# Mask matmuls ahead of the score matmuls in a scores unit of an attention and experts block

### What is the reference?

```python
q = (x @ Wq.T + bq).reshape(B, T, H, D)
k = (x @ Wk.T + bk).reshape(B, T, H, D)
scores = jnp.einsum('bqhd,bkhd->bhqk', q, k) * attn_scale[0]
scores = jnp.where(mask[None, None], -jnp.inf, scores)
attn = jax.nn.softmax(scores, axis=-1)
out = jnp.einsum('bhqk,bkhd->bqhd', attn, v).reshape(B, T, C)
...
x = x + _layernorm(attention(_layernorm(x)))
x = x + _layernorm(ffn(_layernorm(x)))
```

### Which lines change?

In a scores unit the mask matmuls are issued first, with `start=True`, over the first 128 columns of each head; the score matmuls accumulate onto them over the full width and carry `stop=True`. The wait for a group's queries and keys moves from ahead of the unit to between the two. Both kinds of matmul skip a check of accumulation groups by the language.

```diff
                 if not (isinstance(b, int) and b == 0 and g == 0 and u < 2):
                     pe.wait_ge(maxes_done, n6 - 1)
-                if u == 0:
-                    pe.wait_ge(kq_in[g], b * (16 * GROUP_DMAS) + 16 * GROUP_DMAS)
...
                 for bank, js in zip(banks, heads_of):
-                    nc.tensor.matmul(bank[:, :, 0:width], qd[0:ROWS, g, P * t:P * t + P],
-                                     km[0:ROWS, g, js[0]:js[-1] + 1, P * t:T], start=True, stop=False)
+                    nc.tensor.matmul(bank[:, :, 0:P], ident_bf[:, :],
+                                     mask_bf[:, :].unsqueeze(1).broadcast_to([P, len(js), P]),
+                                     start=True, stop=False, skip_group_check=True)
+                if u == 0:
+                    pe.wait_ge(kq_in[g], b * (16 * GROUP_DMAS) + 16 * GROUP_DMAS)
                 for bank, js in zip(banks, heads_of):
-                    last = nc.tensor.matmul(bank[:, :, 0:P], ident_bf[:, :],
-                                            mask_bf[:, :].unsqueeze(1).broadcast_to([P, len(js), P]),
-                                            start=False, stop=True)
+                    last = nc.tensor.matmul(bank[:, :, 0:width], qd[0:ROWS, g, P * t:P * t + P],
+                                            km[0:ROWS, g, js[0]:js[-1] + 1, P * t:T],
+                                            start=False, stop=True, skip_group_check=True)
                 last.then_inc(scores_ready, 1)
```

### What does the profiler show before the change?

The page is one execution under the profiler, slowest core; times in us unless marked ns, Lnnn a source line. Parts: engine busy times, 40 slices in busy tenths (PEclk is TensorE's granted clock), DMA queues, the critical chain, the costliest instruction groups (busy, mean ns, idle before and its releaser), DMA issues.

```text
span 647.5 us, 12361 instructions
## 1 busy us (share of the span) xinstructions
PE 590.2 (91%) x3624; PEld 383.9 (59%) x3624; DVE 469.6 (73%) x941; ACT 362.6 (56%) x649; POOL 306.4 (47%) x449
## 2 busy tenths in 40 slices
PE   3588999999999999999999999878998879999993
PEld 2254556556556556655655656445876568888882
DVE  3776666876867867877877777894697987667764
ACT  3056676666656665665765756645546345555551
POOL 5713444534533632642552553543474435556653
PEclk9999999999989989999999999959999979999997
DMA  8320210220220220221221223000102011011001
GB/s 271 94 37 18 53 30 19 54 61 16 53 61 7 57 40 26 52 41 36 49 43 38 48 43 105 2 26 8 32 2 82 1 49 27 24 49 49 6 10 32
DMA packets 20717, 28.33 MB, mean 44 GB/s; under 512 B 4273, under 2 KB 9041, under 8 KB 20561
## 3 DMA queue, kind: packets, MB, share of 16 engines
q1 hardware_dynamic: 20688, 28.00, 17.8%
HBM read 9.11 MB, written 6.29 MB: 24 GB/s over the span
## 4 chain that ended last, share of the span: by engine, by line
PE 63%; DVE 18%; POOL 6%; issue 5%; ACT 5%; DMA 1%; SPq 0%; DVEq 0%; ACTq 0%; POOLq 0%
PE ps_b L473 11%; PE ps_o L489 10%; PE ps_a L440 9%; DVE negmax L961 4%; PE ps_a L400 4%; PE ps_a L402 4%; PE ps_a L401 4%; PE ps_a L443 4%; DVE after L923 3%; PE ps_m L499 2%; DVE bst L913 2%; PE ps_o L400 2%; PE ps_o L401 2%; PE ps_o L402 2%; POOL rstd L1274 2%
## 5 line engine op out<-in xcount | busy, mean ns | idle before, releaser
L768 ACT ACTIVATE pt<-ps_b 128x512 f32<-128x512 f32 (+1 forms) x352 | 190.9, 558 | 127.8 <-PE ps_b L473 123.5
L961 DVE TENSOR_REDUCE negmax<-ps_a 128x2 f32<-128x1024 f32 (+2 forms) x192 | 196.9, 1041 | 47.3 <-PE ps_a L443 45.3
L473 PE MATMUL ps_b<-qd,km 104*128 104x256 f32 (+3 forms) x512 | 169.7, 391 | 5.4 <-ACT pt L768 4.1
L1397 POOL TENSOR_TENSOR km<-pt,km 128x512 fp32r<-128x512 f32 x72 | 93.3, 1295 | 87.9 <-ACT km L859 86.9
L473 PEld LDWEIGHTS ps_b<-qd,km 104*128 104x128 f32 x512 | 85.8, 196 | 74.9 <-ACT pt L768 37.2
L440 PE MATMUL ps_a<-km,qd 96*128 96x512 f32 (+1 forms) x352 | 116.3, 405 | 14.0 <-DMA km<-qk_split 7.3
L1297 POOL TENSOR_SCALAR_AFFINE_SELECT pt<-pt 64x512 f32<-64x512 f32 x128 | 88.4, 691 | 76.5 <-ACT pt L768 56.3
L489 PE MATMUL ps_o<-pt,vaug 128*32 128x512 f32 (+3 forms) x1024 | 98.6, 460 | 1.8 <-POOL pt L1302 1.8
L852 ACT ACTIVATE pt<-ps_a,b13c 128x512 f32<-128x512 f32 x72 | 49.2, 685 | 63.3 <-PE ps_a L402 63.1
L1193 DVE SCALAR_TENSOR_TENSOR pt<-ps_a,b13c,pt 128x512 f32<-128x512 f32 x64 | 47.9, 748 | 39.6 <-PE ps_b L625 29.8
L440 PEld LDWEIGHTS ps_a<-km,qd 96*128 96x128 f32 x352 | 63.3, 200 | 20.5 <-DVE negmax L961 10.4
(11 more groups left out here) (142 smaller groups left out, 810.5 us busy)
## 6 DMA issues: line engine op xcount, KB each, us to landing
qd<-qk_split SPq DMA_DIRECT2D x32, 128.0 KB
km<-qk_split SPq DMA_DIRECT2D x128, 32.0 KB
qd<-qk_split SPq DMA_DIRECT2D x32, 64.0 KB
km<-qk_split SPq DMA_DIRECT2D x128, 16.0 KB
xfT_kept<-xfs_hi SPq DMA_DIRECT2D x8, 256.0 KB, 2.1
xfT_kept<-xfs_lo SPq DMA_DIRECT2D x8, 256.0 KB, 2.2
xfT_hi<-xfT_kept SPq DMA_DIRECT2D x8, 256.0 KB, 3.1
xfT_lo<-xfT_kept SPq DMA_DIRECT2D x8, 256.0 KB, 3.3
```

What stands on the lines that cost most here:

```text
L473: last = nc.tensor.matmul(bank[:, i * width:i * width + width], km[0:ROWS_SHIFTED, g, j, P * k:P * k + P], qd[0:ROWS_SHIFTED, g, 0:width], ...
L768: nc.scalar.activation(pt[:, k, heads[0]:heads[0] + len(heads), T - width:T], src, ACT.Exp).then_inc(exps_done, 1)
L961: nc.vector.tensor_reduce(negmax[:, g % 2, t, heads[0]:heads[0] + len(heads)], src, AX.X, ALU.max, negate=True).then_inc(maxes_done, 1)
L1397: nc.gpsimd.tensor_tensor(h_lo[p % 3], hbuf[p % 3], h_hi[p % 3].bitcast(F32), ALU.subtract).then_inc(h_split, 1)
```

### What were the times without the change?

| | |
|---|---|
| median of 3 runs | 649.75 us (647.11 to 650.5) |
| the profiled execution | 649.92 us, span 647.5 us |
| TensorE matmuls (PE) | 590.2 us, 91% of the span |
| TensorE weight loads (PEld, overlap PE) | 383.9 us, 59% |
| VectorE (DVE) | 469.6 us, 73% |
| ScalarE (ACT) | 362.6 us, 56% |
| GpSimd (POOL) | 306.4 us, 47% |
| score matmuls of the units, L440 | 352, 116.3 us busy, 405 ns mean |
| mask matmuls of the units, L443 | 352, 64.0 us busy, 258 ns mean |
| the chain that ended last | PE 63%, DVE 18%, POOL 6%, issue 5%, ACT 5% |

### Faster or slower?

New time over old: 0.9954, so close to no change.

The kernel after takes 646.61 us (median of 17 runs, 644.93 to 651.68) against 650.12 us before (17 runs, 647.11 to 653.78). The ratio is 0.9954, 95% interval [0.9934, 0.9974]: 0.26% to 0.66% faster, 1.7 to 4.3 us. The profiled execution took 647.16 us.

The account below looks back on a forecast made before the run. TensorE was taken to set the pace during attention; +1.8 us from units before value matmuls, less 0.2 to 0.4 us for the moved key wait, summed to about +1.4 us, 651.2 us; predicted 651 us, range 647 to 656.

Parts of the forecast that it names:

- In units that wait for nothing the order cancels: Most scores units: the uncovered 0.06 us load moves between mask and score matmuls, while the work behind gets its load covered.
- Units that the value matmuls follow lose 0.06 us each, +1.8 us in all: About 30 first units of a group: value loads, eight in 0.16 us, were hidden already, so 0.06 us each is lost.
- The waits for row maxima are only 6.4 us and so off the path: TensorE's waits for a free scores buffer: 13 waits, 6.4 us in all, which stay unchanged.
- TensorE sets the pace while attention runs: Attention: TensorE is busy in nine tenths of nearly every slice, so a scores unit's cost to TensorE moves the time.
- The moved key wait is worth 0.2 to 0.4 us: Start of the kernel: two mask matmuls now fit in the 7.3 us key wait, gaining 0.2 to 0.4 us.
- VectorE gets its scores 0.06 us later in a unit: Within a scores unit: VectorE's scores come about 0.06 us later, but TensorE seldom waits for it.
- The strongest way to the other side: Buffer and hidden waits shorten as the small mask load starts units quicker; half of 6.4 us goes, giving 646.4 us.
- slow outcome: A full 0.11 us load exposed in most of the 192 scores units, giving near 665 us.

### Why was the prediction wrong?

The prediction was 651 us, 1.2 us slower than before, with a range of 647 to 656. Measured were 646.61 us against 650.12 us, ratio 0.9954 [0.9934, 0.9974].

**The main cause.** A scores unit that must wait for VectorE to free its buffer gets through faster with the masks first; all other units cost the same. This is shown, and it accounts for about half of the gain. Before, the first thing behind such a wait was the 128-column fp32 weight load of the score matmuls, with no matmul left to cover it. Now it is the mask's bf16 load; the fp32 load runs beside the mask matmuls, and the load of the work behind the unit beside a long score matmul. From the end of the wait to the end of the next `scores_T` matmul (the second scores matmul, which follows most units) a waiting unit took 1.09 us before and 0.98 us after; a unit that doesn't wait takes 0.98 us, counted from its first matmul, in both kernels. Made to wait about 60 times in place of 13, by letting each unit wait for the maxima of the unit just before it, the kernel took 715.15 us in the old order and 701.87 us in the new, 13.3 us apart where the plain kernels are 3.5 us apart; at the rate of stretches with equal clock 6.7 us of it are the order's. With the masks first at only the two places of an iteration that wait, nine of the 32 groups took 108.05 us, against 108.36 us before and 108.03 us with the change everywhere.

The mean weight loads in the loop of after, from the groups by shape of PEld (line, shapes, count; busy us, mean ns; idle before):

```profile
L444 PEld LDWEIGHTS ps_a<-km,qd 96*128 96x128 f32 x303 | 47.3, 192 | 0.4
L438 PEld LDWEIGHTS ps_a<-mask_bf,ident_bf 128*128 128x128 bf16 x304 | 20.3, 99 | 25.5 <-issue 11.3 <-DVE negmax L962 9.5
```

The record of a score load is 192 ns and of a mask load 99 ns, 0.09 us apart where a waiting unit gained 0.11 us. That it is the load, and not the shorter first matmul, rests on these records and on the rows of a waiting unit; no run changed the load alone. The Trainium skill, "TensorE: Matmul & The Clock Gate", section "Weight-path perf modes — Fast Weight Load (FWL) and DoubleRow", says that the fast load is on where there are 128 weights and the type is not FP32. The trace agrees: both loads have 128 columns, and the bf16 one is recorded at about half of the fp32 one.

**Where it lies.** The opening, from the arrival of the keys to the first shift transposes, went from 11.85 to 11.12 us; with the key wait back ahead of the unit it was 11.23 us, so 0.62 us is the order and 0.11 us the moved wait. The loop gained 0.33 us in nine groups, which makes 31 / 9 x 0.33 = 1.1 us in all; by the other traces with new order in the loop (0.23 to 0.31 us) it is 0.8 to 1.1 us. Together that is 1.5 to 1.9 us of the 3.5 us between the medians, about the low end of the interval of 1.7 to 4.3 us. The rest is not shown to come from the order; what the traces show beside it is the granted clock. Between the first and third shift transposes (one a group) before took 24.92 us and after 23.69 us. Before has a stretch at the half clock there, from 48 to 52 us of the span, and so have the traces with the masks first in the opening alone (25.27 us), in all but the opening (24.94 us) and at the two waiting places (24.95 us). After has none behind about 39 us, nor has the kernel with the masks first everywhere and the key wait put back (24.12 us). Later it goes the other way: in the rest of the loop after has three such stretches and before two. Whether the new order leads to fewer of them or the executions were luckier is open: one trace of each can't tell, and no run held the clock fixed.

**Point by point.**

- *In units that wait for nothing the order cancels.* Right: 0.82 us from the end of the work before to the end of the work after, in both kernels.
- *Units that the value matmuls follow lose 0.06 us each, +1.8 us in all, since the small loads of the values were hidden already.* This term of the sum failed, and with it the sign. Without a wait such units took the same within 0.01 us in both orders, from the end of the work before to the end of the work after (1.52 to 1.54 us where the trace has all eight value matmuls); with a wait 1.69 us in place of 1.74. The value loads were not hidden in either order: the first is recorded as beginning only with the value matmuls. Before, these start 0.22 us after the mask pair (160.12 and 160.34 us), where a `scores_T` matmul starts 0.10 us after it (143.03 and 143.13 us), so the work behind the masks was held up here too. That eight of the loads take 0.16 us did not show them hidden. These units are also not the first of a group, as the prediction had it, but the fourth, placed first.
- *The waits for row maxima are only 6.4 us and so off the path.* This step failed too: the gain behind these waits was put at nothing in the sum. The sum of the waits was read as the most that could be won there. The waits stayed (6.4 us before, 7.1 us after); what fell was the weight load behind each, which the trace counts as a longer matmul and not as idle time: in before a waiting score pair of 512 columns lasts 0.73 us and one that doesn't wait 0.62 us.
- *TensorE sets the pace while attention runs.* Not alone in the opening. There a unit waits for the maxima of the unit two before it with little else in between (before, the weight loads of four of the nine units stood idle 0.22 to 0.94 us until maxima came), and the matmuls go at half pace. But for the moved key wait this stage was not priced, and the order gave 0.62 us in it.
- *The moved key wait is worth 0.2 to 0.4 us.* Right in kind, too large: 0.11 us.
- *VectorE gets its scores 0.06 us later in a unit.* Right: a unit of 512-column scores between two 384-column matmuls ended 0.65 us after the work before it, in place of 0.59 us, and it cost nothing that shows.
- *The strongest way to the other side: units start quicker on the small mask load, 646.4 us.* Units did start quicker, and the time came near, though not by shorter waits; by the traces the order accounts for about half of the gain, so that the time agrees is in part luck.

The size of a load was read about right: the sum took 0.06 us, a waiting unit gained 0.11 us, and 0.11 us is the step of the logits before, which the prediction kept for its slow outcome. The Trainium skill, "TensorE: Matmul & The Clock Gate", section "LDWEIGHTS (loading the stationary operand)", puts a load in ns at its columns over 1.2, an estimate of 107 ns for 128 columns. The step of 0.11 us agrees; the recorded 192 ns of a 128-column fp32 load do not, and the measured step is what counted here.

### What carries over to other kernels?

Behind a semaphore wait the first weight load had no matmul to hide under, and it was paid each time (0.11 us here): where several matmuls of an accumulation group may go in any order, put the one with the cheapest load first, and a long one last so that it covers the load of the next work. Count the units that wait, not the microseconds that they wait, to price this. Where an effect is 0.3% and the clock moves the runs by as much, compare stages of equal clock between traces: their lengths repeated within about 0.03 us in the old order here (11.85, 11.86, 11.86 us; 108.36, 108.39 us) and within 0.10 us in the new (108.03 to 108.13 us), where medians of twelve runs could not tell the halves of the change apart.

### What did the runs show of the hardware?

The nine scores units that open the kernel ran at half pace in every trace: a pair of 512-column score matmuls starts 0.99 us ahead of the masks there (23.78 and 24.77 us in before), against 0.47 us later. But the granted clock of this stage is recorded as 1.00 in some traces (before, and with masks first in the opening alone) and as 0.50 in others (after, and with masks first everywhere but the key wait put back). So a mean clock of 0.97 in one run and 0.96 in another need not mean a faster run: the profiled execution of before has 0.967 and took 649.92 us, that of after 0.956 and took 647.16 us.

An accumulation that starts on the first 128 columns of a head and goes on over the full width cost no time that shows: 0.82 us for a unit and its neighbour either way.
